# Gathering the first three half chunks from the raw node features, ahead of the projected table

## The edit

The senders of the first three chunks are loaded at the very start, cast, transposed by three matmuls and copied into `idx[0]`, `idx[1]` and a new `idx_third`. GpSimd therefore gathers for chunks 0 to 2 without `idx_ready`. The halves (0, 0), (0, 1) and (1, 0) are gathered from `x`, so before the table is stored; the wait for the table stands ahead of half (1, 1). Each of these three halves is then projected in place, in four groups that go through the node phase's buffers (transpose, copy, matmul, copy back to `rows`): two behind the last node group, the third at the head of chunk 1. The edge columns of chunk 0 are interleaved with the groups of the first two. The last constants are awaited only ahead of the chunk loop, and `w0_groups` is made by VectorE with a mask instead of by two selections on GpSimd.

```diff
+RAW = ((0, 0), (0, 1), (1, 0))
+RAW_GROUPS = 4
+FIRST = 3
...
+            sp.dma_start(src_first[:, :, :], src2[0:FIRST * V, :].rearrange("(c t) p -> t c p", t=V))\
+              .then_inc(first_loaded, 16)
             sp.wait_ge(const_step, 1)
...
-            for ring in range(RING):
-                pool.wait_ge(proj_saved[ring], 16 * (NODE_GROUPS // RING) + (32 if ring == 0 else 0))
-
             def chunk(k, b, at, norms):
                 c = 2 * k + b
-                pool.wait_ge(idx_ready, c + 1)
+                if from_chunk(at, FIRST):
+                    pool.wait_ge(idx_ready, c - 1)
+                else:
+                    pool.wait_ge(first_idx, 1)
+                column = idx_third if at == 2 else idx[b]
                 for h in range(2):
+                    if at is not None and (at, h) == (RAW[-1][0], RAW[-1][1] + 1):
+                        for ring in range(RING):
+                            pool.wait_ge(proj_saved[ring], 16 * (NODE_GROUPS // RING) + (32 if ring == 0 else 0))
+                    rows_of = x if at is not None and (at, h) in RAW else table
                     if from_chunk(at, 2):
                         pool.wait_ge(msg_ready, 2 * (c - 2) + h + 1)
...
-                        pool.indirect_dma_start(rows[b][h][:, v - h * HALF_V, :], None, table[:, :],
-                                                bass.IndirectOffsetOnAxis(ap=idx[b][:, v:v + 1], axis=0))\
+                        pool.indirect_dma_start(rows[b][h][:, v - h * HALF_V, :], None, rows_of[:, :],
+                                                bass.IndirectOffsetOnAxis(ap=column[:, v:v + 1], axis=0))\
...
+            pe.wait_ge(first_cast, 2)
+            for c in range(FIRST):
+                last = nc.tensor.matmul(row_ps[:, c * V:(c + 1) * V], src_first_f[:, c, :], row_select[:, :],
+                                        start=True, stop=True)
+            last.then_inc(first_transposed, 1)
...
-            pe.wait_ge(xT_copied, NODE_GROUPS + 1)
-            pe.wait_ge(proj_copied, NODE_GROUPS + 1)
-            pe.wait_ge(const_step, CONST_STEPS)
-            pe.wait_ge(const_pool, 12)
...
+            def transpose_edges(g, c, h, v0, v1):
+                if v0 == 0:
+                    pe.wait_ge(gathered[c][h], 16 * HALF_V)
+                if (c, h) == RAW[2] and v0 == 0:
+                    pe.wait_ge(hid_copied, 16)
+                    pe.wait_ge(w_used, 8)
+                pe.wait_ge(xT_copied, g - 1)
+                for i, v in enumerate(range(v0, v1)):
+                    last = nc.tensor.transpose(hid_ps[g % 2][:, i * P:(i + 1) * P], rows[c][h][:, v, :], ident[:, :])
+                last.then_inc(xT_ready, 1)
+
+            def project_edges(groups):
+                before = None
+                for g, c, h, v0, v1 in groups:
+                    transpose_edges(g, c, h, v0, v1)
+                    if before is not None:
+                        project_nodes(g - 1, (g - 1) % 2, before)
+                    before = [P] * (v1 - v0)
+                project_nodes(g, g % 2, before)
+                pe.wait_ge(xT_copied, g + 1)
+                pe.wait_ge(proj_copied, g + 1)
...
+                if at == 1:
+                    project_edges(raw_groups(2, 3))
                 if has_next(at):
                     transpose_rows(*nxt, at_next)
...
+            project_edges(raw_groups(0, 2))
+            pe.wait_ge(const_step, W0_MADE)
             hidden(0, 0, 0, 0)
+            pe.wait_ge(const_loaded, 16 * CONST_DMAS)
             hidden(0, 0, 0, 1)
+            pe.wait_ge(const_step, CONST_STEPS)
             each_chunk(pe, chunk)
...
             cast_rows(0, 1, 1)
-            edge_norms(0)
-            gaussians(0)
-            act.wait_ge(const_step, CONST_STEPS)
+            act.wait_ge(const_step, WUP)
+            for i, group in enumerate(raw_groups(0, 2)):
+                copy_edges(*group)
+                if i == 1:
+                    edge_norms(0)
+                if i == 3:
+                    gaussians(0)
+            act.wait_ge(const_loaded, 16 * CONST_DMAS)
             silus(0, 0, 0)
...
+            dve.wait_ge(first_transposed, 1)
+            for c, column in enumerate((idx[0], idx[1], idx_third)):
+                last = nc.vector.tensor_copy(column[:, :], row_ps[:, c * V:(c + 1) * V])
+            last.then_inc(first_idx, 1)
...
+                    elif at is not None and (at, h) in RAW:
+                        dve.wait_ge(proj_copied, raw_done(at, h))
...
-            edge_columns(0, 0, 0)
+            columns = edge_column_steps(0, 0, 0)
+            for i, (g, c, h, v0, v1) in enumerate(raw_groups(0, 2)):
+                copy_xT(g, g % 2, n=(v1 - v0) * P)
+                if i in (0, 3, 4):
+                    next(columns)
+            for _ in columns:
+                pass
             dve.wait_ge(const_loaded, 16 * CONST_DMAS)
```

More of the change, by code:

```diff
@@ L98, in build @@
         w0_raw = sb("w0_raw", [CENTERS, HID])
-        w0_wide = sb("w0_wide", [P, 8, 2, HID])
-        w0_keep = sb("w0_keep", [P, 8, 2, HID])
+        w0_mask = sb("w0_mask", [P, 8, 2])
         w0_groups = sb("w0_groups", [P, 8, 2, HID])
@@ L117, in build @@
         zeros = sb("zeros", [P, P])
+        src_first = sb("src_first", [V, FIRST, P], I32)
+        src_first_f = sb("src_first_f", [P, FIRST, P])
+        idx_third = sb("idx_third", [P, V], I32)
         x_ring = sb("x_ring", [P, RING, NG, P])
@@ L222, in build @@
         const_pool = sem("const_pool")
+        first_loaded = sem("first_loaded")
+        first_cast = sem("first_cast")
+        first_transposed = sem("first_transposed")
+        first_idx = sem("first_idx")
         const_step = sem("const_step")
@@ L303, in each_chunk @@
         def each_chunk(eng, body):
-            for c in (0, 1):
+            for c in range(4):
                 body(c // 2, c % 2, c, False)
-            with eng.Fori(1, LAG // 2) as k:
+            with eng.Fori(2, LAG // 2) as k:
                 body(k, 0, None, False)
@@ L336, in last_tiles, with raw_groups, raw_done @@
                     if at != CHUNKS - 1 or v % 2 == 0 or v // 2 < LAST_B]
+        def raw_groups(first, end):
+            for i, (c, h) in list(enumerate(RAW))[first:end]:
+                for j in range(RAW_GROUPS):
+                    yield NODE_GROUPS + 1 + RAW_GROUPS * i + j, c, h, 4 * j, min(4 * j + 4, HALF_V)
+        def raw_done(c, h):
+            return NODE_GROUPS + 1 + RAW_GROUPS * (RAW.index((c, h)) + 1)
         VECTOR_STEPS = ("clip", "embedding", "norm_a", "norm2", "norm_eps", "norm_inv", "unit", "recv",
@@ L576, in _ @@
             step(nc.gpsimd.iota(pcol_i[:, 0:1], pattern=[[1, 1]], base=0, channel_multiplier=1))
-            step(nc.gpsimd.memset(ident[:, :], 0.0))
+            step(nc.gpsimd.memset(row_select[:, :], 0.0))
+            n = step(nc.gpsimd.memset(ident[:, :], 0.0))
+            pool.wait_ge(const_pool, n)
+            sel = row_select[:, :].rearrange("p (t s) -> p t s", s=2)
+            assert step(nc.gpsimd.affine_select(out=sel, in_=sel, compare_op=ALU.not_equal, fill=1.0, base=0,
+                                                pattern=[[-1, T], [-T, 2]], channel_multiplier=1)) == SELECT_MADE
+            assert step(nc.gpsimd.affine_select(out=ident[:, :], in_=ident[:, :], compare_op=ALU.not_equal, fill=1.0,
+                                                base=0, pattern=[[-1, P]], channel_multiplier=1)) == IDENT_MADE
             step(nc.gpsimd.memset(group_low[:, :], 1.0))
-            n = step(nc.gpsimd.memset(row_select[:, :], 0.0))
+            n = step(nc.gpsimd.memset(w0_mask[:, :, :], 1.0))
             pool.wait_ge(const_pool, n)
[L581 to L589, removed]
+            step(nc.gpsimd.affine_select(out=group_low[:, :], in_=group_low[:, :], compare_op=ALU.is_ge,
+                                         fill=0.0, base=0, pattern=[[1, P]], channel_multiplier=-CENTERS))
+            n = step(nc.gpsimd.affine_select(out=w0_mask[:, :, :], in_=w0_mask[:, :, :], compare_op=ALU.is_ge,
+                                             fill=0.0, base=0, pattern=[[-CENTERS, 8], [-HID, 2]],
+                                             channel_multiplier=1))
             pool.wait_ge(const_pool, n)
@@ L593, in _ @@
                                          channel_multiplier=CENTERS))
+            assert step(nc.gpsimd.affine_select(out=w0_mask[:, :, :], in_=w0_mask[:, :, :], compare_op=ALU.is_ge,
+                                                fill=0.0, base=CENTERS - 1, pattern=[[CENTERS, 8], [HID, 2]],
+                                                channel_multiplier=-1)) == MASK_MADE
+            pool.wait_ge(const_step, 1)
             step(nc.gpsimd.affine_select(out=earlier[:, :], in_=ones[:, :], compare_op=ALU.is_gt, fill=0.0,
                                          base=0, pattern=[[-1, P]], channel_multiplier=1))
[L598 to L607, removed]
-            for ring in range(RING):
```

(83 more changed lines are left out.)

## The program it belongs to

```python
xs = s @ W_up0 / f32(MUL) ** 0.5                            # node features, projected
xv = jnp.einsum('nmc,mk->nkc', v, W_up1) / f32(MUL) ** 0.5
ss = xs[senders]                                            # a row for every edge
vv = xv[senders]
w = (silu(silu(emb @ mlp_w0 + mlp_b0) @ mlp_w1 + mlp_b1) @ mlp_w2 + mlp_b2).reshape(-1, 4, MUL)
m0 = w[:, 0] * ss
m1 = w[:, 1][:, :, None] * ss[:, :, None] * Y1[:, None, :]
m2 = w[:, 2][:, :, None] * vv
m3 = w[:, 3] * (jnp.einsum('emc,ec->em', vv, Y1) / SQ3)
...
msg_s = jax.ops.segment_sum(mid_s, receivers, num_segments=num_nodes)
msg_v = jax.ops.segment_sum(mid_v, receivers, num_segments=num_nodes)
...
x = _layernorm(x + out / 16, axis=-1)
```

## Baseline

| | |
|---|---|
| time, median of 3 runs | 3935.97 us (3934.89 to 3936.07) |
| the profiled execution | 3944.28 us, span 3942.5 us |
| GpSimd (POOL) busy | 2902.8 us (74%), of it 2898.2 in 3071 gathers of L626 |
| TensorE (PE) busy | 3078.0 us (78%) |
| VectorE (DVE) busy | 2659.9 us (67%) |
| ScalarE (ACT) busy | 1545.5 us (39%) |
| granted TensorE clock | 0.914 of full speed |

### Its profile

One profiled execution on the slowest core, in us unless ns is written; L12 is line 12 of the kernel. 1 busy time (PEld: TensorE's weight loads), 2 busy tenths in 40 slices (PEclk: granted clock), 3 DMA queues, 4 the chain that ended last, 5 costly groups with the idle time before them and its releaser, 6 DMA issues. The chain is left out here.

```text
span 3942.5 us, 71709 instructions
## 1 busy us (share of the span) xinstructions
PE 3078.0 (78%) x15508; PEld 2005.4 (51%) x15508; DVE 2659.9 (67%) x6621; ACT 1545.5 (39%) x2549; POOL 2902.8 (74%) x3087
## 2 busy tenths in 40 slices
PE   6777777777878787778788777878787787878777
PEld 5554444544555555455555555545454554555454
DVE  5665665666666767676666777667666766766677
ACT  3332333344344434444443444444334444433443
POOL 3777777777777777777777777777777777777774
PEclk8998898899998999898898999999899999999899
DMA  7222222222222222222222222222222222222221
GB/s 224 61 59 60 61 61 56 63 64 64 63 62 63 64 65 65 64 65 62 62 65 64 64 64 65 64 63 65 64 65 64 65 64 63 65 64 65 64 65 52
DMA packets 264472, 264.09 MB, mean 67 GB/s; under 512 B 117911, under 2 KB 215138, under 8 KB 264274
## 3 DMA queue, kind: packets, MB, share of 16 engines
q0 software_dynamic: 98272, 201.46, 19.9%
q1 hardware_dynamic: 151488, 55.12, 5.6%
q10 hardware_dynamic: 14642, 6.85, 0.6%
HBM read 241.32 MB, written 28.21 MB: 68 GB/s over the span
## 5 line engine op out<-in xcount | busy, mean ns | idle before, releaser
L626 POOL DMA_INDIRECT rows<-projected,idx x3071 | 2898.2, 944 | 989.5 <-issue 921.3
L773 PE MATMUL win_ps<-msg,one_hot 128*64 128x256 f32 x6250 | 868.5, 413 | 0.0
L946 ACT ACTIVATE h<-hid_ps,bias 128x448 f32<-128x448 f32 x896 | 555.9, 633 | 670.7 <-PE hid_ps L733 379.0
L752 PE MATMUL w_ps<-w_diag,h 128*128 128x256 f32 x3136 | 811.2, 379 | 0.0
L733 PE MATMUL hid_ps<-h,w_diag 128*128 128x448 f32 x896 | 539.9, 690 | 340.3 <-ACT h L946 340.3
L1221 DVE TENSOR_TENSOR msg<-w_ps,rows 128x256 f32<-128x256 f32 (+1 forms) x896 | 344.4, 384 | 656.9 <-PE w_ps L752 656.9
L729 PE MATMUL hid_ps<-emb,w_groups 128*128 128x224 f32 x1792 | 498.2, 443 | 319.1 <-DVE emb L1145 302.4
L773 PEld LDWEIGHTS win_ps<-msg,one_hot 128*64 128x64 f32 x6250 | 423.5, 145 | 560.3 <-issue 423.5
L752 PEld LDWEIGHTS w_ps<-w_diag,h 128*128 128x128 f32 x3136 | 579.8, 191 | 107.5
L729 PEld LDWEIGHTS hid_ps<-emb,w_groups 128*128 128x128 f32 x1792 | 412.6, 241 | 414.5 <-issue 353.3
L748 PE MATMUL w_ps<-b_rows,ones_bf 128*128 128x512 bf16 (+1 forms) x896 | 317.7, 355 | 178.5 <-DVE msg L1230 173.1
(11 more groups left out here) (128 smaller groups left out, 2396.4 us busy)
## 6 DMA issues: line engine op xcount, KB each, us to landing
stage<-projected SPq DMA_DIRECT2D x6048, 0.5 KB
rows<-projected,idx POOLq DMA_INDIRECT x3071, 2.5
stage<-projected ACTq DMA_DIRECT2D x864, 0.5 KB
old_sum<-node_sum SPq DMA_DIRECT2D x112, 64.0 KB
node_sum<-new_sum SPq DMA_DIRECT2D x112, 64.0 KB
ln_in<-node_sum SPq DMA_DIRECT2D x98, 64.0 KB, 1.9
node_sum<-in_x SPq DMA_DIRECT2D x1, 6250.0 KB, 22.9
out_nodes<-ln_out SPq DMA_DIRECT2D x97, 64.0 KB
```

Source lines behind the costliest of these rows:

```text
L626: pool.indirect_dma_start(rows[b][h][:, v - h * HALF_V, :], None, table[:, :], bass.IndirectOffsetOnAxis(ap=idx[b][:, v:v + 1], axis=0))\
L752: last = nc.tensor.matmul(bank[:, 2 * P * j:2 * P * (j + 1)], h2[b][:, t * P:(t + 1) * P], w2_diag[:, :], start=False, stop=j == len(pairs ...
L773: last = nc.tensor.matmul(win_ps[s * WINDOW:(s + 1) * WINDOW, 0:MSG], one_hot[b][:, v, :], msg[h][:, v - h * HALF_V, 0:MSG], start=v < 2, ...
L946: nc.scalar.activation(to[:, i * HCOL:(i + 1) * HCOL], hid_ps[n % 2][:, 0:HCOL], ACT.Silu, bias=bias01[:, layer:layer + 1]).then_inc(hid_c ...
```

## Forecast, written ahead of the run

The prediction took GpSimd's gathers, one every 1.25 us, to bound the kernel. Chunk 3's indices 13 us earlier, less 4 us for the node phase, gave about -9 us: 3927 us, range 3914 to 3938.

## Measured

The kernel now needs 0.77% less time.

The changed kernel takes 3908.89 us (median of 4 runs, 3907.23 to 3910.85) against 3935.43 us (4 runs, 3934.02 to 3936.07): a ratio of 0.9923, with an interval of 0.9910 to 0.9936.

A forecast was written before the change was run, and what follows sets the result against it.

The forecast's parts named there:

- The forecast gain of 9 us: Whole kernel: chunk 3's indices 13 us earlier, less 4 us charged to the node phase, sum to about -9 us.
- the 52 us of early gathers: Node phase: 42 gathers moved into GpSimd's wait for the table, at 1.25 us each; little of it can stay.
- 13 us less 4 for the node phase: Chunk 3: indices 13 us earlier than 159.2; early gathers cost the node phase's DMA engines 9 us, of which 4 are charged.
- forecast 146 and the 4 of the node phase: Chunk 3: indices ready near 146 us, before the 4 us charged for early gathers in the node phase.
- 70 and 4: First hidden layer: starts near 70 us against 66.4 before; the 4 us charged to the node phase are counted apart.
- the end moves by as much as the unbroken run of gathers starts earlier: Whole kernel: GpSimd's gathers bound it at 1.25 us each, so an earlier unbroken run moves the end equally.
- the 34.5 us that GpSimd waited for indices: GpSimd from 54.1 us on: its only waiting apart from the 1.25 us gather cadence, 34.5 us in all.
- the clock of TensorE: Rival of the experiments, 140 to 600 us: TensorE's higher granted clock sped the compute; idle instructions would change nothing; no chance given.
- The strongest way to the other side: Node phase pays all 9 us, edge groups put 20 us more before chunk 0: chunk 3 16 us later, 3952 us; slower 0.09.

## Review

### Why the prediction was half right

The time was forecast as 3927 us, in a range of 3914 to 3938, and it is 3908.9. The direction and the early part were right; a second gain, larger than the first, was missed. The forecast gain of 9 us had a cause that holds; the other 16 or so came by luck, from something that neither the change nor the forecast was about.

That the kernel is bound by GpSimd's gathers, one every 1.25 us, and that little of the 52 us of early gathers can stay, was right. The gathers start 48.5 us earlier, and the first gather of chunk 3 starts only 10.2 us earlier (148.99 us instead of 159.21), after waits of 19.85 us for messages of chunk 0 to free a buffer and of 15.95 us for indices of chunk 3. The forecast for this part was 13 us less 4 for the node phase, so 9. Its terms nearly hold: indices at 148.0 us (forecast 146 and the 4 of the node phase), first hidden layer at 72.2 (70 and 4), the table's first gather 6.8 us later than before, at 60.87 us, as the node phase went on beside gathers at a DMA share of 1.07.

That "the end moves by as much as the unbroken run of gathers starts earlier" was the step that failed. It took the 34.5 us that GpSimd waited for indices as a small constant that the change leaves alone. About 15 us of them are the ordinary gap of 0.3 us, in 51 waits; the 19.3 us left were standstill over its cadence, from 606 us on, and they went with the change (0.8 us). They came from a second loop of work that was as long as GpSimd's: SyncE's turn of row fetches and loads, on which ScalarE's casts, the hidden layers and with them the indices wait. It took 72.4 us for a pair of chunks in chunks 4 to 17, over GpSimd's 68.7, so the lead of indices over gathers was used up by 606 us. After the change it took 67.0.

The main cause of the larger part of the gain is where SyncE's first chunk loop lies in its instructions, and no work that the change moved. Each return to the loop's head cost 5.0 us before and 0.7 after, with 10 instruction fetches of 8.2 KB from 140 to 600 us instead of 33. With nothing but 16 idle instructions (increments of a semaphore that nobody reads) ahead of that loop, the kernel before took 3919.2 us instead of 3933.7, with 5 such fetches, the return at 0.7 us, the pair at 67.7 and no gather late. The changed kernel, with 230 idle instructions there, had a return of 3.2 us and took 3931.7 us, no longer told apart from the kernel before (0.9977 to 1.0004); some 5 us of that loss are the idle instructions' own delay of chunk 3. With the loop in a good place on both sides, the early gathers are worth 3919.2 - 3908.9 = 10.3 us, nearly the 9 forecast; where the loop pays 3 us (230 idle instructions on either side: 3926.5 and 3931.7), they bring nothing that the scatter of those runs (3921.9 to 3932.5 and 3922.6 to 3940.2) would show: GpSimd starts earlier and then waits longer for indices (18.6 us instead of 5.9).

The trace has 300 SyncE instructions in one turn of that loop, which begins behind 332 others before, 348 with 16 idle ones and 602 after the change (562 and 832 with 230 idle ones; a loop ahead of it is counted once). The Trainium skill, Runtime: NRT & Kernel Launch, Instruction fetch mechanics, has an engine hold two blocks of 256 instructions, with a fetch to wait for when a branch leads out of them. The runs agree as far as they go: by blocks of 256 the good places are 92 and 90 (348 and 602 less whole blocks), the bad ones 76, 50 and 64, and 300 instructions fit into two blocks only from some places on. Where a block ends can be read from the trace before: SyncE stands still behind the branch to the head (2.4 us near 440 us) and again three instructions on (2.0 us), with one packet of instructions in each. If a block ends there, at 79 (76 and three more), and 256 further on, the loop lies in three blocks from 76, 50 and 64 and in two from 92 and 90, as the times have it; the second loop, of 312 instructions, lies in two in all five kernels and never pays. From 76 the first end comes three instructions behind the head, and both standstills make the 5.0 us; from 50 and 64 it comes 29 and 15 instructions behind it, and only the one behind the branch is seen (3.2 us). The place of the ends is worked out from these five kernels and not measured apart.

That the clock of TensorE was behind it was a rival, with 0.94 after against 0.91 before from 140 to 600 us. It fell: in the kernel before, with 16 idle instructions, the clock was 0.91 as well, and a pair of chunks took 67.7 us instead of 72.4.

The strongest way to the other side, a node phase and edge groups that put 20 us more ahead of chunk 0, did not come: the first hidden layer started 5.8 us later than before (72.17 instead of 66.41), and ran behind work of TensorE that had hardly stopped.

### What to carry to other kernels

Where the engine that bounds a kernel has even short waits in steady state (here 34.5 us of 3942), another loop may be as long as its own; ask what paces that one before summing up, since a small shift of either is then worth more or less than it seems. A long loop on an engine that only issues DMAs can pay at each return (here 3.2 or 5.0 us with 300 instructions), seen as a gap between the last DMA of a turn and the first of the next; a few idle instructions ahead of it show whether its place is the cause. And a change that writes out turns of a loop moves all code behind it: compare the returns of both kernels before giving the gain to the work that was moved.

### What the runs showed of the hardware

SyncE's return to the head of a loop of 300 instructions took 0.7, 3.2 or 5.0 us, by nothing but the number of instructions ahead of it. In the costly places 33 or 34 packets of 8.2 KB of instructions were fetched from 140 to 600 us instead of 5 or 10, some 5 a turn, with two of them inside a return of 5.0 us and one inside a return of 3.2. The second loop, of 312 instructions, took 0.6 us in all five kernels.

The kernels in which gathers waited for indices scattered more: 3923.7 to 3942.7 us in 15 runs of the kernel before, against 3918.8 to 3920.1 in 4 runs with 16 idle instructions. Why is open; 4 earlier runs of the kernel before lay within 2.1 us.
